# Feed-forward group 0 loaded at tile 40 into rows of its own, and worked on between the last attention tiles

### What does this kernel compute?

```
x = x + LN(attn(LN(x)))          # 8 sequences x 1024 tokens x 128 channels, causal, one head
y = LN(x)
for l in range(2):               # DEPTH = 2
    h = shift_token(y)           # second half of the channels from the token before
    q, k, v = split(h @ wqkv[l]) # 8 heads x 64
    q, k = rotary_xpos(l2norm(q) * qs, l2norm(k) * ksc)
    y = y + local_attention(q, k, v) @ wo[l]      # window 64, looks one window back
    h = shift_token(y)
    a, g = split((layernorm(h) * lg + lb) @ w1[l] + b1[l])   # HID = 341 each
    y = y + (a * gelu(g)) @ w2[l] + b2[l]
out = x + LN(y)
```

### Which lines change?

The rows `hc` move out of the attention's region into 1024 columns of their own, at the end of `region`, which grows by as much. The loads of groups 0 and 1 are issued behind tile 40's, when the rows of the first 16 tiles are updated. Group 0's statistics and norm move into VectorE's slot 63, its turn into TensorE's slot 63 (into bank 0), its two evacuations to the head of ScalarE's slot 64, its low part into VectorE's slot 64, and the three blocks of its `up` into TensorE's slots 64 and 65, in banks that the attention has done with. Group 1's statistics move to the end of VectorE's slot 64, and its turn stands before the last projection. `up` of group 1 waits for all three gates of group 0, since the two use other banks.

```diff
--- before.py
+++ after.py
@@ -31,7 +31,7 @@
 BAND_NEG = -1.0e26
 WA_LOADS, WF_LOADS = 6, 12
 DMA = 16
-REGION = 13824
+REGION = 14848
 
 
 def build_program(nc, x, W, b, wqkv, q_scale, k_scale, wo, ln_g, ln_b, w1, b1, w2, b2, xpos, out):
@@ -135,9 +135,9 @@
         wrowsum = sb("wrowsum", [P, 2, HEADS])
 
 
-        used[0] = 2 * DIM
-
         hc = part(2, GT, DIM)
+
+        used[0] = 2 * DIM + 2 * GT * DIM
         hid_tail = part(2, GT * P)
         hcT = part(GT * P)
         w_1 = sb("w_1", [P, 2 * HID])
@@ -196,6 +196,10 @@
         def group_rows(g):
             return ys[:, (g >> 1) * (TPB + 1) + 1 + (g & 1) * GT:(g >> 1) * (TPB + 1) + 1 + (g & 1) * GT + GT, :]
 
+        def up_banks(g, m):
+
+            return ((0, 1), (6, 3), (4, 5))[m] if g == 0 else (2 + m, 5 + m)
+
         def hidden(gu, m):
 
             return hid_tail[:, gu] if m == NB - 1 else hid[:, gu * (NB - 1) + m]
@@ -314,10 +318,11 @@
                     if t:
                         values_on(l, t - 1)
                     values_own(l, t)
-
-                sp.wait_ge(S["ss_ok"], (l + 1) * TILES)
-                shifted_group(l, 0, 0)
-                shifted_group(l, 0, 1)
+                    if t == 40:
+                        sp.wait_ge(S["updated"], l * TILES + 4 * GT)
+                        shifted_group(l, 0, 0)
+                        shifted_group(l, 0, 1)
+
                 def groups_of(bt):
                     for gu in range(2):
                         sp.wait_ge(S["c_t_ps"], l * GROUPS + 2 * bt + gu - 1)
@@ -622,6 +627,9 @@
                     return 0 <= t < TILES
 
                 def slot(t):
+                    if t == TILES:
+                        act.wait_ge(S["wf_ld"], DMA * WF_LOADS * (l + 1))
+                        hT_evac(0)
                     if here(t - 2):
                         pt_evac(t - 2, 0)
                     if here(t):
@@ -645,12 +653,9 @@
                     if here(t - 2) and t - 2 < TILES - 1:
                         ot_evac(t - 2)
 
-                for t in range(-2, TILES + 2):
-                    slot(t)
-
                 def hT_evac(g):
                     act.wait_ge(S["c_t_ps"], l * GROUPS + g + 1)
-                    A(hcT, bank(2), ACT.Identity, bias=ln_cols[:, 1:2], scale=ln_cols[:, 0:1]).then_inc(S["c_hT"], 1)
+                    A(hcT, bank(2 if g else 0), ACT.Identity, bias=ln_cols[:, 1:2], scale=ln_cols[:, 0:1]).then_inc(S["c_hT"], 1)
                     act.wait_ge(S["c_hT"], l * GROUPS + g + 1)
                     A(hcT_hi[:], hcT, ACT.Copy).then_inc(S["c_hi"], 1)
 
@@ -658,11 +663,7 @@
                     for m in blocks:
                         o, n = HBLK[m]
                         act.wait_ge(S["c_g_ps"], NB * (l * GROUPS + g) + m + 1)
-                        A(gel[0:n, m, :], bank(5 + m)[0:n], ACT.Gelu, bias=b_1[0:n, 1, m:m + 1]).then_inc(S["c_gel"], 1)
-
-                act.wait_ge(S["wf_ld"], DMA * WF_LOADS * (l + 1))
-                hT_evac(0)
-                ot_evac(TILES - 1)
+                        A(gel[0:n, m, :], bank(up_banks(g, m)[1])[0:n], ACT.Gelu, bias=b_1[0:n, 1, m:m + 1]).then_inc(S["c_gel"], 1)
 
                 def final_apply(g, tiles=range(GT)):
                     act.wait_ge(S["f_rs"], g + 1)
@@ -678,11 +679,16 @@
                         last = A(hc[:, g & 1, i, :], hc[:, g & 1, i, :], ACT.Identity, bias=fnm[:, i:i + 1], scale=frs[:, i:i + 1])
                     last.then_inc(S["c_hn"], 1)
 
+                for t in range(-2, TILES + 2):
+                    slot(t)
+
+                gelus(0, (0,))
+                ot_evac(TILES - 1)
                 if l == DEPTH - 1:
                     group_norm(1)
-                for g in range(0, GROUPS):
-                    if g:
-                        hT_evac(g)
+                gelus(0, (1, 2))
+                for g in range(1, GROUPS):
+                    hT_evac(g)
                     if l == DEPTH - 1 and g + 1 < GROUPS and g:
                         group_norm(g + 1)
                     if l < DEPTH - 1 or g < 3:
@@ -962,13 +968,15 @@
                 def slot(t):
                     if here(t):
                         rotate(t, 0)
+                    if t == TILES - 1:
+                        group_stats(0, 0)
                     if here(t + 1):
                         h_low(t + 1)
                     if here(t - 2):
                         probs_norm(t - 2, 0)
                         probs_norm(t - 2, 1)
-                    if t == TILES + 1:
-                        group_norm(0, 0)
+                    if t == TILES:
+                        group_low(0)
                     if here(t + 1):
                         rotate(t + 1, 1)
                         sumsq(t + 1)
@@ -983,7 +991,7 @@
                     if t == 1:
                         ff_weights()
                     if t == TILES - 1:
-                        group_stats(0, 0)
+                        group_norm(0, 0)
 
                 def group_stats(g, gu):
                     wait_then_go(*group_loaded(l, g, gu), 4 + gu)
@@ -1005,19 +1013,14 @@
 
                 for t in range(-1, TILES + 2):
                     slot(t)
-
-                V.memset(hid_tail[64:P], 1.0).then_inc(S["ones"], 1)
-                group_low(0)
-                residual(TILES - 1)
-
-                dve.wait_ge(S["updated"], (l + 1) * TILES)
-                dve.wait_ge(S["ones"], l + 1)
-                dve.sem_inc(S["stream"], 1)
+                    if t == TILES:
+                        V.memset(hid_tail[64:P], 1.0).then_inc(S["ones"], 1)
+                        group_stats(1, 1)
 
                 def gate(g, gu, m):
                     o, n = HBLK[m]
                     dve.wait_ge(S["c_gel"], NB * (l * GROUPS + g) + m + 1)
-                    V.scalar_tensor_tensor(out=hidden(gu, m)[0:n], in0=bank(2 + m)[0:n], scalar=b_1[0:n, 0, m:m + 1],
+                    V.scalar_tensor_tensor(out=hidden(gu, m)[0:n], in0=bank(up_banks(g, m)[0])[0:n], scalar=b_1[0:n, 0, m:m + 1],
                                            in1=gel[0:n, m, :], op0=ALU.add, op1=ALU.mult).then_inc(S["c_hid"], 1)
 
                 def group_residual(g, gu, end=False):
@@ -1048,9 +1051,15 @@
 
                 def gslot(g, gu, first=False, after=2):
 
-                    if after >= 2:
+                    if after >= 2 and not first:
                         group_stats(g + 2, gu)
                     gate(g, gu, 0)
+                    if first:
+                        residual(TILES - 1)
+                        dve.wait_ge(S["updated"], (l + 1) * TILES)
+                        dve.wait_ge(S["ones"], l + 1)
+                        dve.sem_inc(S["stream"], 1)
+                        group_stats(g + 2, gu)
                     if l == DEPTH - 1 and g >= 2:
                         final_stats(g - 2)
                     gate(g, gu, 1)
@@ -1064,7 +1073,6 @@
                     if not first:
                         group_residual(g - 1, 1 - gu)
 
-                group_stats(1, 1)
                 if l + 1 < DEPTH:
                     group_norm(1, 1)
                 gslot(0, 0, first=True)
@@ -1286,6 +1294,9 @@
                 def slot(t):
                     if here(t - 3):
                         project(t - 3)
+                    if t == TILES + 1:
+                        pe.wait_ge(S["k_t"], (l + 1) * TILES)
+                        up(0, (1,))
                     if here(t + 2):
                         xt(t + 2)
                         if t == -2:
@@ -1295,11 +1306,18 @@
                         turn_q(t)
                     if here(t - 2):
                         values(t - 2)
+                    if t == TILES + 1:
+                        up(0, (2,))
                     if here(t + 2):
                         qkv(t + 2, 1)
                         qkv(t + 2, 0)
+                    if t == TILES:
+                        pe.wait_ge(S["wf_lo"], l + 1)
+                        up(0, (0,))
                     if here(t - 1):
                         turn_probs(t - 1, 0)
+                    if t == TILES - 1:
+                        turn_h(0, 0)
                     if here(t):
                         wscores(t)
                     if here(t + 1):
@@ -1307,35 +1325,28 @@
                     if here(t - 1):
                         turn_probs(t - 1, 1)
 
-                for t in range(-2, TILES + 2):
-                    slot(t)
-
-                def turn_h(g, gu, first=False):
+                def turn_h(g, gu):
                     G = l * GROUPS + g
                     pe.wait_ge(S["c_hn"], G + 1)
-                    if not first:
+                    if g == 0:
+                        pe.wait_ge(S["q_rot"], (l + 1) * TILES)
+                    elif g > 1:
                         pe.wait_ge(S["c_hid"], NB * (G - 1) + 1)
                     for i in range(GT):
-                        last = tr(bank(2, P, i * P), hc[:, gu, i, :], ident[:])
```

(39 more changed lines are left out.)

### What did one profiled run look like?

One profiled execution on the slowest core, in us unless ns is written; L12 is line 12 of the kernel. 1 busy time (PEld: TensorE's weight loads), 2 busy tenths in 40 slices (PEclk: granted clock), 3 DMA queues, 4 the chain that ended last, 5 costly groups with the idle time before them and its releaser, 6 DMA issues.

```text
span 1600.8 us, 44412 instructions
## 1 busy us (share of the span) xinstructions
PE 1471.2 (92%) x15904; PEld 1195.4 (75%) x15904; DVE 1360.7 (85%) x3272; ACT 1236.8 (77%) x3857; POOL 1024.7 (64%) x1012
## 2 busy tenths in 40 slices
PE   5999995899999999999699979999999999996997
PEld 3776763688888888888578858888888887874886
DVE  4787866999999999999567779999999999984776
ACT  3666662799999999999644449999999999984786
POOL 4344345788888888888321168888888888871455
PEclk9999997999999999999899979999999999997999
DMA  5000001111111122111111211211211111111132
GB/s 164 5 1 1 1 1 22 39 44 43 43 43 44 43 46 45 44 43 42 37 31 40 53 32 43 46 43 44 46 44 43 44 43 44 44 37 33 41 73 74
DMA packets 125817, 66.09 MB, mean 41 GB/s; under 512 B 89460, under 2 KB 108832, under 8 KB 125600
## 3 DMA queue, kind: packets, MB, share of 16 engines
q1 hardware_dynamic: 125600, 63.24, 17.1%
HBM read 8.92 MB, written 4.19 MB: 8 GB/s over the span
## 4 chain that ended last, share of the span: by engine, by line
PE 39%; DVE 36%; issue 16%; ACT 7%; POOL 1%; ACTq 0%; POOLq 0%; DVEq 0%
DVE wnegmax L939 10%; DVE ss L913 9%; DVE region L923 9%; PE PS L1102 7%; PE PS L1349 5%; PE PS L1104 5%; PE PS L1167 5%; ACT region L583 5%; PE PS L1103 5%; PE PS L1140 4%; PE PS L1155 2%; PE PS L1123 2%; DVE hT_lo L905 2%; DVE region L934 2%; DVE ys L957 2%
## 5 line engine op out<-in xcount | busy, mean ns | idle before, releaser
L448 POOL TENSOR_TENSOR rr<-ss,half_neg 128x16 f32<-128x16 f32 x128 | 372.7, 2912 | 173.4 <-DVE region L934 173.0
L600 ACT ACTIVATE region<-PS,wnegmax 128x128 f32<-128x128 f32 x1024 | 364.7, 383 | 15.5 <-DVE wnegmax L939 1.6
L426 POOL TENSOR_TENSOR region<-region 128x512 f32<-128x512 f32 x256 | 323.4, 1284 | 33.1 <-DVE region L923 33.1
L923 DVE TENSOR_TENSOR region<-PS,tab 128x1024 f32<-128x1024 f32 x256 | 312.1, 1219 | 30.2 <-ACT region L583 16.4
L600 ACT ACTIVATION_READ_ACCUMULATOR region<-PS,wnegmax 128x1 f32 x1024 | 228.3, 223 | 0.0
L1102 PE MATMUL PS<-w_qkv_hi,hT_hi 128*128 128x512 f32 x384 | 179.9, 468 | 26.7 <-DVE hT_lo L905 14.8
L583 ACT ACTIVATE region<-PS 128x512 f32<-128x512 f32 x256 | 154.0, 601 | 53.7 <-PE PS L1104 53.5
L950 DVE TENSOR_TENSOR region<-region,PS 128x512 f32<-128x512 f32 x256 | 175.9, 687 | 8.8
L939 DVE TENSOR_REDUCE wnegmax<-PS 128x4 f32<-128x512 f32 x256 | 173.6, 679 | 10.1 <-PE PS L1274 10.1
L1234 PE MATMUL PS<-ident,region 128*128 128x128 f32 x1024 | 156.6, 276 | 19.2 <-DVE region L950 17.4
L615 ACT ACTIVATE region<-PS 128x512 f32<-128x512 f32 x256 | 156.6, 612 | 22.2 <-PE PS L1234 22.2
(11 more groups left out here) (129 smaller groups left out, 3287.1 us busy)
## 6 DMA issues: line engine op xcount, KB each, us to landing
region<-region SPq DMA_DIRECT2D x254, 128.0 KB, 2.3
xs<-in_L_attn_x SPq DMA_DIRECT2D x8, 512.0 KB, 4.0
region<-ys SPq DMA_DIRECT2D x128, 32.0 KB, 1.7
region<-ys SPq DMA_DIRECT2D x32, 128.0 KB
out<-ys SPq DMA_DIRECT2D x16, 256.0 KB, 2.3
region<-ys SPq DMA_DIRECT2D x128, 28.0 KB, 1.8
region<-ys SPq DMA_DIRECT2D x32, 112.0 KB
region<-ys SPq DMA_DIRECT2D x128, 3.8 KB, 1.9
```

The source lines that it names most:

```text
L426: return pool.tensor_tensor(halves(rsum[:, s * INNER:(s + 1) * INNER]), halves(terms[:, s, 0, :]), halves(terms[:, s, 1, :])[:, :, ::-1, : ...
L448: pool.tensor_tensor(rr[:], ss[:, t % 2, :], half_neg[:], ALU.pow).then_inc(S["rr_ok"], 1)
L600: last = A(wprob[:, r, g, :], bank(3 + r, P, g * P), ACT.Exp, bias=wnegmax[:, h:h + 1], accum_out=wrowsum[:, u, 4 * r + g:4 * r + g + 1])
L923: V.tensor_tensor(terms[:, s].rearrange("p a (h d) -> p a h d", d=DH), bank(s).rearrange("p (h d) -> p h d", d=DH).unsqueeze(1).broadcast_ ...
```

### How fast was the old version?

| | |
|---|---|
| time, median of 3 runs | 1601.89 us (1600.43 to 1602.56) |
| the profiled execution: its own time, and its span | 1602.58 us, 1600.8 us |
| granted TensorE clock, mean | 0.971 |
| busy: PE, DVE, ACT, POOL | 1471.2 us (92%), 1360.7 us (85%), 1236.8 us (77%), 1024.7 us (64%) |
| chain that ended last, by engine | PE 39%, DVE 36%, issue 16%, ACT 7%, POOL 1% |

### Faster or slower?

Faster: a run takes 1.5% less time than it did.

| | before | changed |
|---|---|---|
| median | 1601.49 us (1600.43 to 1602.56, 4 runs) | 1577.61 us (1576.16 to 1578.37, 4 runs) |
| ratio, 95% interval | | 0.985 (0.9833 to 0.9867) |
| span of the profiled execution | 1600.8 us | 1575.1 us |
| busy PE, DVE, ACT, POOL | 1471.2, 1360.7, 1236.8, 1024.7 us | 1460.8, 1360.2, 1238.6, 1025.2 us |

23.9 us less. VectorE, ScalarE and GpSimd are busy as long as before, within 2 us: no work went away, waits did. TensorE's 10.4 us less of busy time are for the same 15904 matmuls, at a mean granted clock of 0.981 instead of 0.971.

The account below looks back on a forecast made before the run. The prediction took a chain of waits, not an engine, to bound the kernel where the change acts. 7.9 + 1.8 + 6.5 - 2.0 = 14.2 us a layer, 28 us for two, gave 1574 us, 8 times in 10 between 1566 and 1583.

Parts of the forecast that it names:

- The hole: VectorE's idle time before group 0's statistics, waiting for their load, at each attention's end: predicted gone, 7.9 us a layer less.
- 1.8 us of clock: TensorE's matmuls in the stretch with the hole, granted 0.56 of the clock: at full clock some 1.8 us less.
- The joint: From the first turn to group 1's first product, 13.5 us: estimated 7 us afterwards, so 6.5 us less a layer.
- The cost of the work put between the last tiles: Group 0's turn, evacuation and products between the last tiles, partly in TensorE's waits: 2 us a layer allowed against the gain.
- The eight issues at tile 40: Extra load issues of about 0.66 us each: should hide in the slack of loads made tiles ahead.

### Why was the prediction right, and which term was too small?

The forecast was 1574 us (1566 to 1583), and the kernel took 1577.6 us instead of 1601.5. The main cause of the 23.9 us is the place of the first feed-forward groups' load in the sync engine's in-order list. With that load at tile 40 in rows of its own, and nothing else changed, the kernel took 18.3 us less; with the load only two tiles further up, in the old rows, 18.5 us less; with the rows of its own alone it took 1601.2 us, the time of before. In the kernel before, these two stand ahead of the load, which went out at 779.52 us: the last sum of squares, which it has to wait for, and 12 us later the value copy that is next to it in the list.

```profile
766.89 0.44 DVE L915 TENSOR_SCALAR ss<-ss 128x16 f32<-128x16 f32 x1
...
779.02 0.46 SPq L279 DMA_DIRECT2D region<-region  x1
```

- **The hole: 7.9 us a layer, and 1.8 us of clock with it, 9.7 in all. Right.** VectorE stood still for 7.92 us before group 0's statistics, and the last tiles' softmax work behind them stood with it. With the load alone, the stretch from the last tile's first rotation to its last value products fell from 28.6 to 19.4 us in both layers: 9.2 us. In the kernel before it ran partly at a granted clock of 0.56; with the load alone, at 1.00. The wait is 7.9 of the 9.2 us; no run parts the other 1.3 into the clock, which I had at 1.8, and the rest. That the queues of VectorE, ScalarE and GpSimd work in order is what the Trainium skill states ("Perfetto Trace Analysis", Tensor Engine Instruction (MATMUL, LD_WEIGHTS): "strict FIFO"). The 7.92 us agree, since the softmax work behind the statistics had its inputs at 778.0 us and began at 784.9.
- **Why the load was late: not said.** The prediction said that the load is issued late, 4.17 us ahead of its use; the shared rows might have been why. They were not: the sum of squares that frees them was done at 767.3 us, and the load was issued at 779.5, behind a value copy that waited for its own tile.
- **The joint, from the last tile's value products to the first product of group 1: 13.5 us to an estimated 7. Right in size, in part by luck.** Measured 6.7 us in layer 0 and 7.6 (from 14.9) in layer 1, so 6.8 and 7.4 us less against the 6.5 forecast. But the prediction's list of what is left there (projection, residual, a group's statistics, two gates, a low part) misses the last block of group 0's products and group 1's turn, 2.0 of layer 0's 6.7 us. Early statistics alone are not enough: with group 1's statistics early, but group 0's products still behind the last residual, the joint was 12.9 us and the kernel 4.3 us faster than with the load alone. The reverse, early products with late statistics, was not run.
- **The cost of the work put between the last tiles: "I allow 2 us". Too small; this is the term that failed in size.** Set against the load alone, the end of the attention is longer by 4.1 us in layer 0 (23.5 against 19.4, both at full clock) and 4.2 us in layer 1. It isn't hidden in waits: the softmax of the last two tiles goes round all engines, and each of its steps stands in a list behind some of the new work. The delay grows by 1.2 us up to tile 62's row maximum (group 0's statistics stand ahead), by 1.3 up to tile 63's row maxima (its turn and low part), by 0.7 up to its normalization (the memset and group 1's statistics) and by 0.9 up to its value products (a block of products). Which piece costs what is read from this order alone: with the memset and group 1's statistics put ahead of the row maxima, and the low part behind them, the stretch stayed as long (23.6 and 23.8 us).
- **The sum with the measured sizes:** 9.2 + 7.1 - 4.2 = 12.1 us a layer, 24 us for two; measured 23.9. The 0.5 us too many for the hole and the 0.6 too few for the joint cancel; what is left of the error, 2.1 us a layer, is the cost.
- **The eight issues at tile 40 hide. Right.** In layer 0 they go out from 599.4 to 605.6 us. The changed kernel's rotations are 0.60 us ahead of those of before at 590 us, 0.57 at 622 and 0.64 at 769.

What the larger part of the diff earned is therefore little. Group 0's turn, evacuations and products between the tiles give 5.3 to 6.2 us a layer back at the joint, against the kernel with the early load and group 1's early statistics, and cost 4.2 us before it. In medians the changed kernel (1577.61 and 1578.64 us in two sets) stands 0.4 to 1.4 us below that kernel (1579.0 us), which is inside the intervals. Whether that part gains anything is open; that the load gave some 77% (18.3 of 23.9 us) is shown.

### What carries over to other kernels?

Where an engine waits for a DMA, look first at what stands ahead of that DMA in its issuer's list: the data and the space may have been free long before, and moving the issue up cost nothing here (12 us lay between the two). Work moved from a joint into the drain of a pipeline isn't free even where engines show waits (4.2 us a layer here), since the drain is itself a chain over all of them; price it by how far it pushes the next step of the last tile, not by the idle time that it is put into. Separate the cheap part of a change (a load's place) from the costly part (eight moved pieces of work) before crediting either.

### What did the runs show of the hardware?

TensorE's granted clock near the joints isn't fixed by the program. Between two profiles of the same changed kernel it differs in corresponding stretches: in the first, 0.67 behind the last rotation in layer 0 and 1.00 in layer 1's first products of the feed-forward,

```profile
772.80:778.00 5.20, 5.20 (x55) 4.74 (x56) 2.26 (x5) 2.55 (x10) 2.04 (x5) 0.67 0.04 10
...
1451.20:1456.10 4.90, 4.90 (x24) 3.84 (x25) 2.75 (x11) 3.46 (x7) 1.56 (x4) 1.00 0.00 0
```

and in the second the other way round, 1.00 and 0.73:

```profile
772.00:777.20 5.20, 5.20 (x89) 4.60 (x91) 3.88 (x10) 3.67 (x17) 2.49 (x5) 1.00 0.04 9
...
1448.80:1455.20 6.40, 6.38 (x24) 4.99 (x25) 2.75 (x11) 3.40 (x7) 1.56 (x4) 0.73 0.00 0
```

The values are means over a stretch of the two levels, 1.2 and 2.4 GHz. TensorE had been busy for 1.90 of the 4.2 us ahead of the fall in the first profile, and for 1.88 of 4.20 us at the same place in the second, where it didn't fall. The same 18 products of group 1 and the turn behind them took 4.9 us at full clock and 6.4 us at 0.73, so a stretch like this differs by 1.5 us between single profiles for that alone. One place fell in both: layer 0's first products of group 1 ran at 0.74 in the first profile and at 0.62 in the second. The Trainium skill says of the start of a kernel that the same kernel can show different numbers of matmuls at the lower rate from run to run ("TensorE: Matmul & The Clock Gate", What's actually happening). Here it shows in the middle of one.
